# An attention block and a two-of-eight expert layer on one core: the encoder in place, rows by head pairs, other routing, expert tiles without a loop

**Profile.** One profiled execution on the slowest core, in us unless ns is written; L12 is line 12 of the kernel. 1 busy time (PEld: TensorE's weight loads), 2 busy tenths in 40 slices (PEclk: granted clock), 3 DMA queues, 4 the chain that ended last, 5 costly groups with the idle time before them and its releaser, 6 DMA issues.

```text
span 1587.6 us, 23129 instructions
## 1 busy us (share of the span) xinstructions
PE 1395.8 (88%) x7909; PEld 808.3 (51%) x7910; DVE 1044.5 (66%) x1177; ACT 1143.2 (72%) x822; POOL 276.2 (17%) x252
## 2 busy tenths in 40 slices
PE   6869989998999899957998999997359999999996
PEld 5435545454544455525333333333247677767774
DVE  8665577978888957678456566668864444545443
ACT  5898998999999999954899999996702222322221
POOL 3123101111000010000000000000013555545553
PEclk9989999999999999978999999999689999999998
DMA  8995359999988586540989899975841222222222
GB/s 141 229 249 147 129 162 318 272 298 274 324 284 298 204 222 188 167 157 22 358 306 314 310 317 336 311 264 211 317 150 35 41 39 46 39 40 40 40 41 24
DMA packets 133646, 304.21 MB, mean 192 GB/s; under 512 B 59650, under 2 KB 101610, under 8 KB 117966
## 3 DMA queue, kind: packets, MB, share of 16 engines
q1 hardware_dynamic: 111327, 270.70, 47.3%
q0 software_dynamic: 21696, 32.40, 16.4%
q10 hardware_dynamic: 560, 0.27, 0.1%
HBM read 217.68 MB, written 127.12 MB: 217 GB/s over the span
## 4 chain that ended last, share of the span: by engine, by line
PE 43%; ACT 27%; DMA 12%; DVE 12%; issue 5%; POOL 1%; SPq 1%; DVEq 0%; POOLq 0%; ACTq 0%
PE ps L1407 17%; ACT ring L723 13%; ACT ring L729 12%; PE ps L1563 11%; PE ps L1575 9%; DMA mask<-in_adj_t 5%; DVE ring L988 3%; PE ps L1434 2%; DMA stage<-xw_scratch 2%; DMA e_scratch<-ring 2%; DMA w_scratch<-xc 1%; DVE bnst L1114 1%; DVE hb L1295 1%; DVE ring L1144 1%; PE ps L1469 1%
## 5 line engine op out<-in xcount | busy, mean ns | idle before, releaser
L988 DVE TENSOR_TENSOR ring<-ring,mask 128x3328 f32<-128x3328 f32 x156 | 564.0, 3621 | 227.3 <-ACT ring L729 224.7
L1407 PE MATMUL ps<-ring,stage 128*128 128x416 f32 x1664 | 600.3, 524 | 42.2 <-DVE ring L988 27.5
L723 ACT ACTIVATE ring<-f1b,f2h 128x1664 f32<-128x1664 f32 x312 | 506.7, 1669 | 46.3 <-PE ps L1469 15.1
L1407 PEld LDWEIGHTS ps<-ring,stage 128*128 128x128 f32 x1664 | 321.7, 194 | 320.3 <-issue 269.2
L729 ACT ACTIVATE ring<-ring 128x3328 f32<-128x3328 f32 x156 | 462.2, 2963 | 0.1
L1575 PE MATMUL ps<-w2p,hp 128*128 x944 | 302.9, 326 | 0.8 <-DVE hp L1303 0.8
L1563 PE MATMUL ps<-xtp,w1p 128*128 128x128 f16 x2832 | 291.1, 221 | 10.3 <-DVE hb L1295 5.4
L1563 PEld LDWEIGHTS ps<-xtp,w1p 128*128 x2832 | 229.5, 98 | 78.7 <-issue 21.5
L1434 PE MATMUL ps<-ring,stage 128*64 128x416 f32 x1248 | 228.2, 520 | 17.2 <-DMA stage<-xw_scratch 8.6
L881 ACT ACTIVATE ysb<-ps,gate_of 128x256 f32<-128x256 f32 x59 | 28.0, 474 | 248.4 <-PE ps L1575 238.8
L1295 DVE TENSOR_TENSOR hb<-ps,b_sb 128x1024 f32<-128x1024 f32 x59 | 72.2, 1224 | 166.1 <-PE ps L1563 166.1
(11 more groups left out here) (187 smaller groups left out, 809.7 us busy)
## 6 DMA issues: line engine op xcount, KB each, us to landing
e_scratch<-ring SPq DMA_DIRECT2D x52, 1664.0 KB, 7.8
ring<-e_scratch SPq DMA_DIRECT2D x52, 1664.0 KB, 7.8
xc<-in_w SPq DMA_DIRECT2D x64, 256.0 KB, 7.0
w_scratch<-xc SPq DMA_DIRECT2D x64, 256.0 KB, 6.6
mask<-in_adj_t POOLq DMA_DIRECT2D x65, 208.0 KB, 8.4
stage<-xw_scratch SPq DMA_DIRECT2D x156, 64.0 KB, 4.2
f1b<-f_scratch SPq DMA_DIRECT2D x5, 1664.0 KB, 9.5
w1p<-w_scratch SPq DMA_DIRECT2D x8, 1024.0 KB, 7.7
```

The lines of the kernel that those rows point to most:

```text
L723: nc.scalar.activation(slot[:, h * HALF:(h + 1) * HALF], f1b[:, gp % 2, h, :], ACT.Tanh, bias=f2h[:, t * H + (gp % 2) * 2 + h:t * H + (gp ...
L988: nc.vector.tensor_tensor(slot.rearrange("p (h n) -> p h n", h=2), slot.rearrange("p (h n) -> p h n", h=2), mask[:, t:t + 1, :].to_broadca ...
L1407: mm = nc.tensor.matmul(ps[:, h * NB + b, 0:BLK], stage[:, s, h * D:h * D + P], first_slot(g)[:, h * HALF + b * BLK:h * HALF + (b + 1) * BLK],
```

**Starting point.**

| what | value |
|---|---|
| median of three runs | 1593.71 us |
| the profiled execution, its own time | 1589.56 us |
| its span | 1587.6 us |
| mean granted TensorE clock | 0.957 |
| TensorE busy, matmul | 1395.8 us (88%) |
| ScalarE busy | 1143.2 us (72%) |
| VectorE busy | 1044.5 us (66%) |
| chain that ended last | TensorE 43%, ScalarE 27%, DMA 12%, VectorE 12%, issue 5% |

**Reference program.**

```python
# graph layer on layernorm(x); W is (4, 64, 64)
Xw = einsum('hnd,hde->hne', Xh, W)
f1, f2 = einsum('hnd,hd->hn', Xw, V[:, 0, :, 0]), einsum('hnd,hd->hn', Xw, V[:, 1, :, 0])
att = masked_softmax(adj * sigmoid(f1[:, :, None] + f2[:, None, :]), adj)
Xn = batchnorm(heads_to_columns(einsum('hij,hjd->hid', att, Xw)))
emb = batchnorm(elu(Xn @ enc_W.T + b) + Xn)                     # the encoder
Y = einsum('hnd,hed->hne', einsum('hij,hjd->hid', att, emb_by_heads), W)
Yc = elu(heads_to_columns(Y))
x = x + batchnorm(elu(Yc @ dec_W.T + b) + Yc)                   # the decoder
# expert layer on xt = layernorm(x)
top_p, top_i = top_k(softmax(xt @ Wg + bg), 2); top_p /= top_p.sum(-1)
y_e = relu(xt @ W1[e] + b1[e]) @ W2[e] + b2[e]
out = x + sum of top_p * y_e over the two experts of each node
```

**Modification.**

1. Encoder and rows. The encoder and the decoder write their sums into `xc` in place, by blocks of columns, so ring slots 2 and 3 stay free. Three remade tiles (`EARLY = 3`) and three loaded ones are requested ahead of the encoder's end; only one of the three is masked before the last normalisation of the first attention. Rows are made by pairs of heads, in groups of four tiles: pair 0 before the second attention, pair 1 in between its steps 3 to 9. The first four `stage` loads of the second pass are issued together.
2. Routing. The ranks go through a scan in place of doubling steps; the one-hot buffers lie in `x1` (written out by then) and are three; ScalarE makes the column one-hots of two chunks in three (four Abs and a Relu); the table has two rows per chunk in place of three; building waits for the last normalised row, not for its store to HBM.
3. Expert tiles. Every engine's tiles are straight code. The b2 matmul of each tile goes; b2 is loaded to all partitions (1 MB), scaled once by ScalarE, and added by one more VectorE operation of 128 x 256 per tile, with its expert number loaded from SBUF. The expert numbers are packed ten to a word.

```diff
-PACKED = XRING + 2
+PACKED = 10
-EARLY = 2
+EARLY = 3
+GROUP = 4
+ET = -(-T // GROUP)
...
         def each_tile(step):
-            for c in range(FIRST):
-                step((0, c))
-            with eng.Fori(0, (S - FIRST - 3) // XRING) as n:
-                if start:
-                    start((n, FIRST), XRING + 2)
-                for c in range(XRING):
-                    step((n, c + FIRST))
-            ...
+            for c in range(S):
+                step((0, c))
...
 # sync: loads of the second attention
-            load_kept(0)
-            load_kept(1)
-            sp.wait_ge(h_done, UNITS)
-            ...
-            load_kept(2)
+            load_kept(0)
+            load_kept(1)
+            load_kept(2)
             for k in range(STEPS):
-                if k + STAGES == T:
-                    sp.wait_ge(emb_stored, 64)
+                if k in (5, 11):
+                    store_rows(k // 6)
+                if k == T - STAGES:
+                    sp.wait_ge(emb_stored, 32)
+                    for i in range(STAGES):
+                        load_stage(STEPS + T + i)
...
-            sp.wait_ge(map_ready, 1)
-            sp.dma_start(b2p[:, :], b2_dram).then_inc(b2_loaded, 16)
+            sp.wait_ge(out_written, 32)
+            sp.dma_start(b2all, b2.rearrange("(a e) f -> a e f", a=1).to_broadcast([P, E, F])).then_inc(b2_loaded, 16)
...
 # scalar: column one-hots, after the normalised rows
+            for c in range(PAIRS // CHUNK):
+                if c % HOTS == 0:
+                    continue
+                if c >= HOTS:
+                    act.wait_ge(hots_used, c - HOTS + 1)
+                for i in range(CHUNK):
+                    n = c * CHUNK + i
+                    nc.scalar.activation(col_hot[:, c % HOTS, i, :], count[:, :], ACT.Abs, scale=-1.0, bias=place[:, 0, n:n + 1]).then_inc(cols_apart, 1)
+                apart += CHUNK
+                act.wait_ge(cols_apart, apart)
+                nc.scalar.activation(col_hot[:, c % HOTS, :, :], col_hot[:, c % HOTS, :, :], ACT.Relu, scale=-1.0, bias=ones[:, 0:1]).then_inc(cols_made, 1)
...
+            act.wait_ge(b2_loaded, 16)
+            nc.scalar.activation(b2all, b2all, ACT.Copy, scale=Y_SCALE).then_inc(b2_scaled, 1)
...
 # vector
-                second_masks(0, EARLY)
+                second_masks(0, 1)
                 normalise(PASSES - 1)
...
+                        for g in range(ET):
+                            copy_rows(1, g, g + 1)
+                            if g % 2:
+                                second_masks(EARLY + g // 2, EARLY + g // 2 + 1)
...
-                    nc.vector.tensor_tensor(buf_e[:, m, cols], r_src, xc[:, m, cols], ALU.add).then_inc(h_done, 1)
+                    dve.wait_ge(z_done, n0 + KT * (n // KT + 1))
+                    nc.vector.tensor_tensor(xc[:, m, cols], r_src, xc[:, m, cols], ALU.add).then_inc(h_done, 1)
...
-            dve.wait_ge(xn_stored, 32)
+            dve.wait_ge(xn_done, T)
+            dve.wait_ge(out_written, 32)
             for c in range(PAIRS // CHUNK):
-                if c >= 2:
-                    dve.wait_ge(hots_used, c - 1)
-                nc.vector.tensor_tensor(col_hot[:, c % 2, :, :], ...)
-                link(nc.vector.tensor_tensor(tile_hot[:, c % 2, :, 0, :], ...))
-                nc.vector.tensor_tensor(tile_hot[:, c % 2, :, 1, :], ...)
-                nc.vector.tensor_tensor(tile_hot[:, c % 2, :, 2, :], ...)
+                if c >= HOTS:
+                    dve.wait_ge(hots_used, c - HOTS + 1)
+                if c % HOTS == 0:
+                    nc.vector.tensor_tensor(col_hot[:, 0, :, :], spread(place[:, 0, part], P), over(count[:, :], P), ALU.is_equal)
+                ...
+                link(nc.vector.tensor_tensor(in_tile, ...))
+                nc.vector.tensor_tensor(tile_hot[:, c % HOTS, :, :, :], in_tile..., vals..., ALU.mult).then_inc(hots_made, 1)
...
             def add_y(i):
                 s = i[1] % 2
+                e = nc.vector.value_load(eids[0:1, bass.ds(index(i), 1)], min_val=0, max_val=E ** PACKED - 1) & (E - 1)
                 dve.wait_ge(y_high, index(i, 1))
+                link(nc.vector.scalar_tensor_tensor(ysb[:, s, :], b2all[:, bass.ds(e, 1), :].rearrange("p a f -> p (a f)"),
+                                                    gate_of[:, bass.ds(index(i), 1)], ysb[:, s, :], ALU.mult, ALU.add))
                 nc.vector.scalar_tensor_tensor(ysb[:, s, :], ps[:, 4 + s, F:2 * F], gate_of[:, bass.ds(index(i), 1)], ysb[:, s, :],
                                                ALU.mult, ALU.add).then_inc(y_copied, 1)
...
 # tensor
+            def make_rows(pair, g):
+                ...
+                for t in range(t0, min(t0 + GROUP, T)):
+                    last = nc.tensor.matmul(ps[:, group_bank(pair, g), (t - t0) * P:(t - t0 + 1) * P],
+                                            xc[:, pair, t * P:(t + 1) * P], w_scaled_bd[:, pair, :], start=True, stop=True)
+                last.then_inc(et_done, 1)
+            for g in range(ET):
+                make_rows(0, g)
...
             for k in range(STEPS):
+                if 3 <= k < 3 + ET:
+                    make_rows(1, k - 3)
                 second_product(k)
...
-                    if f == 0:
-                        nc.tensor.matmul(ps[:, 4 + s, 0:F], ones2[:, :], b2p[:, bass.ds(e_down * F, F)], start=False, stop=False)
+                    if f == FT // 2 and exists(ahead(i, 3)):
+                        expert(ahead(i, 3))
```

More of the change, by code:

```diff
@@ L330, in build, with spread, over @@
         lgt = buf_e[:, 0, 0:GT * P]
-        f1_tok = raw[:, 1, E * F * 3 // 2 - HALF:E * F * 3 // 2 - HALF + T * H]
+        f1_tok = raw[:, 1, HALF - P - T * H:HALF - P]
         f1_rows = raw[0:T * H, 1, HALF - P:HALF]
         x_tm = x.rearrange("(t p) f -> p t f", p=P)
+        hots = x1[:, E:T, :].rearrange("p t f -> p (t f)")
+        col_hot = hots[:, 0:HOTS * CHUNK * P].rearrange("p (b c n) -> p b c n", b=HOTS, c=CHUNK)
+        tile_hot = hots[:, HOTS * CHUNK * P:HOTS * CHUNK * (P + 2 * S)].rearrange("p (b c a s) -> p b c a s", b=HOTS, c=CHUNK, a=2)
+        chosen = dmw_sb[:, :, :].rearrange("p k f -> p (k f)")[:, 0:2 * T * E].rearrange("p (k t e) -> p k t e", k=2, t=T)
+        kept = emw_sb[:, 0, 0:T * E]
+        in_tile = hot[:, :, :, :].rearrange("p k t e -> p (k t e)")[:, 0:CHUNK * S].rearrange("p (c s) -> p c s", c=CHUNK)
+        vals = top[:, :, :].rearrange("p t e -> p (t e)")[:, 0:4 * T].rearrange("p (a n) -> p a n", a=2)
+        later_ids = slot_i[:, :, :].rearrange("p a n -> p (a n)")[:, 0:S - PACKED // 2]
+        def spread(a, n):
+            return a.rearrange("p (c a) -> p c a", a=1).to_broadcast([P, CHUNK, n])
+        def over(a, n):
+            return a.rearrange("p (a n) -> p a n", a=1).to_broadcast([P, CHUNK, n])
         consts = [(vecs[:, :, :], vec),
@@ L350, in build @@
         e_part, r_part = (raw[:, i, :].rearrange("p (u n) -> p u n", n=BLK) for i in range(2))
+        encoder = [(m, b) for b in range(BLOCKS) for m in range(KT)]
         w_scaled_bd = w_bd[:, :, 0:P]
+        warm = w_bd[:, 0, P:P + 1]
         shift_row = emw_sb[:, 0, :]
@@ L368, in made_slot, with rows_of, group_bank @@
             return ring[:, MAKE_SLOTS[r % 3], :]
+        def rows_of(pair):
+            rows = xc[:, 0, :] if pair else raw[:, :, :].rearrange("p a n -> p (a n)")
+            return rows.rearrange("p (t c) -> p t c", c=P)
+        def group_bank(pair, g):
+            return NB + g % NB if pair else (NB + g) % 8
         def inverse(q):
@@ L533, in _ @@
             load_kept(1)
-            sp.wait_ge(h_done, UNITS)
-            sp.wait_ge(inv_stored, 32 * (PASSES - 1))
-            load_inverse(0)
             load_kept(2)
             for k in range(STEPS):
-                if k + STAGES == T:
-                    sp.wait_ge(emb_stored, 64)
-                if T <= k + STAGES < STEPS:
+                if T <= k < STEPS - STAGES:
                     load_stage(STEPS + k + STAGES)
-                if k % 2 and 3 <= k < 11:
-                    store_rows(*ends[(k - 3) // 2:(k + 1) // 2])
+                if k in (5, 11):
[4 more added lines that the diff above has]
+                        load_stage(STEPS + T + i)
+                if k == T - 1:
+                    sp.wait_ge(e_free, STEPS + T)
+                    sp.wait_ge(inv_stored, 32 * (PASSES - 1))
+                    load_inverse(0)
                 if k % 2 == 0 and k // 2 + 3 < STEPS // 2:
@@ L1092, in elu_last_y, with copy_rows @@
                 nc.vector.scalar_tensor_tensor(y, raw[:, 1, b * BLK:(b + 1) * BLK], 1.0, y, ALU.min, ALU.add).then_inc(y_done, 1)
+            def copy_rows(pair, g0, g1):
+                for g in range(g0, g1):
+                    dve.wait_ge(et_done, ET * pair + g + 1)
+                    t0, t1 = g * GROUP, min((g + 1) * GROUP, T)
```

(128 more changed lines are left out.)

140 lines of the change are left out of this document (48 added, 92 removed).

**Predicted.** The prediction gave each stage its own limit: TensorE for expert tiles, loads for routing, busy ScalarE and TensorE for the second attention. Gains of 25, 14 and 3 us sum to 42 us, giving 1552 us, 8 in 10 between 1534 and 1569.

**After the run.** The kernel now needs 3.4% less time.

The kernel after takes 1538.86 us, the median of four runs (1535.01 to 1541.68), against 1593.33 us of the kernel before beside it: a ratio of 0.9655, 95% interval 0.9625 to 0.9686.

A forecast was written before the change was run, and what follows sets the result against it.

The forecast's parts named there:

- the three stages: Whole kernel: expert tiles counted 25 us, routing 14 us, encoder and second attention 3 us; sum 42 us.
- Expert tiles, counted 25 us: Expert tiles, bound by TensorE: dropping the b2 matmul and looping no more were counted to save 25 us.
- the matmul at 12.5 us: Expert tiles: b2 matmul holds 3.4% of a 75 us chain, 0.21 us a tile; over 59 tiles 12.5 us go.
- the loop at 17 us: Expert tiles: pauses at thirteen loop rounds give about 17 us, which straight code should mostly return.
- one pause of TensorE: Expert tiles, one loop round: about 1.8 us between TensorE's products, of which two transposes need some 0.4.
- VectorE's added sum: Expert tiles: the b2 sum costs about half a microsecond in tiles of some 6 us and should hide.
- Routing, counted 14 us: Routing: an 11 us wait for the normalised rows' store goes and chunks shorten; limited by loads, 14 us counted.
- loads would end last: Routing: expert weights and 1 MB of b2 still arriving, ScalarE scaling b2 before the first tile; loads end near 1174.
- Encoder and second attention, counted 3 us: Rows and second attention: moved rows and one remade tile fewer, partly given back, were counted as 3 us.
- half of the rows: Second attention, steps 3 to 9: TensorE can hardly take 6.8 us of the 13.61 without making ScalarE wait for slots.
- the one remade tile fewer: Encoder to second attention: one remade tile fewer saves 6 us, partly given back.
- The other side: Expert tiles: VectorE's longer part, number load and instruction supply hold TensorE 59 times about 1 us, near 1612 us; slower 0.07.

**Why the prediction was right.**

The forecast was 1552 us, between 1534 and 1569, and 1538.86 was measured. The direction and the order of the three stages were right; the gain was 54.5 us where 42 were counted.

**Main cause.** TensorE bounds the expert tiles, and they gave 31.0 of the 54.5 us between the two profiled executions: with the loop alone put back they took 390.0 us in place of 367.3 and the kernel 1561.15 us in place of 1538.14, and with the b2 matmul alone put back they took 376.0 and the kernel 1551.87, 13 us more, of which the tiles show 8.6. Straight code is worth 22.6 us and the missing matmul 8.6; together 31.2. Routing gave 17.5 and the stretch between the first attention's end and max_index 3.4; the first attention ended 2.6 us earlier, which is scatter, since with the same kernel run again it ended 1.9 us later. That run gained 49.2 us over the kernel before beside it.

**Expert tiles, counted 25 us, gained 31.0.** The prediction put the matmul at 12.5 us from its share of the chain, and the loop at 17 us from one pause of TensorE; of these 29.5 it counted 25, since the loop's part would come back "mostly". Both mechanisms held. Put back one at a time, the matmul cost 8.6 us and the loop 22.6, so one term was too high and the other too low, and it is partly luck that their sum came near. The pause was read well: the round that it was read from stopped TensorE for 1.35 us, and the heads of all 13 rounds together for 15.0 us before and for some 17 with the loop put back. What the one pause did not show is that TensorE also stopped at the second tile of each round, 0.33 to 0.42 us and 4.6 us together with the loop put back. By TensorE's own records from before to after, its idle time in these tiles fell by 17.1 us and its busy time by 14.0, which is close to the two terms; putting the parts back does not split the 31.0 that way, and the difference stays open. That VectorE's added sum hides was right: in the kernel after TensorE waits for no other engine in these tiles but the first and last, only 2.6 us for issue.

**Routing, counted 14 us, gained 17.5.** The step that failed is that loads would end last, near 1174 us, for which the prediction gave no working. They ended earlier: ScalarE began to scale b2 at 1160.2 us, as soon as it had landed, and what the first tile waited for was the first gather, at 1165.8. While they ran, the DMA slices between 1113 and 1158 us showed mostly 380 to 430 GB/s, with one at 214. The kernel before shows mostly the same rates while its loads run, from 1120 to 1165 us; its average of 195 GB/s over 1137 to 1190 holds some 20 us with next to no transfers. With the wait for the store put back alone, routing took 8.9 us more; the other 8.6 us came from normalised rows that are ready sooner (2.8) and a shorter stretch from the first table to the first gather (5.7), whose parts were not run apart.

**Encoder and second attention, counted 3 us.** The profiles show 3.4 us from the encoder to max_index, but that the number fits is luck. The prediction moved half of the rows into the second attention and took it that ScalarE's waits there would give back most of that and of the one remade tile fewer, and 3 us would stay. The waits are there, but by the traces nothing stayed: from the start of the rows to the last product it is 336.3 us before and 334.9 to 338.4 in five executions after. With the rows of pair 1 put back ahead of the attention it is 337.2, and ScalarE waited 31.3 us for slots in place of 30.3. What was gained lies outside, where the prediction had no term: from the end of the first attention to the rows 50.6 to 51.8 us in place of 53.3, and from the last product of the second attention to the end of max_index 58.3 to 59.0 in place of 60.6, with one profiled execution of before. Encoder and decoder write in place there, and less masking stands ahead of the rows; which of these it was, and what the free ring slots alone are worth, was not run.

**The other side.** Instruction supply and VectorE's longer tile were to hold TensorE at every tile, 59 times 1 us. Neither did: 0.56 MB of instructions came in 300 us, and TensorE's pauses in nearly all tiles together were 2.6 us, five of them, one every ten tiles.

**What to carry to other kernels.**

Where one engine bounds a loop, look at what it does at the head of a round, and at more than one: here TensorE stood still for some 1.3 us there and 0.35 us at the round's second tile, which cost more than the supply of the longer code, and straight code gave back 22.6 us. A matmul's share of the chain need not be what it costs; here 0.20 us a tile became 0.15. Work moved into a stage that another engine bounds may gain nothing: half of the rows left the path, and the stage behind grew by as much. A wait for a store that is there only because a buffer is reused is worth moving the buffer: with that wait put back routing took 8.9 us more here.

**What was not expected of the hardware.**

Straight code of the expert tiles fetched 0.56 MB of instructions between 1200 and 1500 us, and five pauses of about 0.5 us on TensorE were all that showed there as issue time; they come every 59.3 us, once in ten tiles, as often as TensorE reads a new word of expert numbers. With the loop put back two instruction packets came in the same stretch, so its pauses, some 1.3 us at the head of each of 13 rounds, were not waits for instructions. Moving half of the rows, some 6.4 us, off the path into the second attention did not bring its end nearer: from the start of the rows to the last product it took 336.7 us, 337.2 with those rows put back ahead, and ScalarE waited for slots for 30.3 and 31.3 us.
